# Clearing earlier stages' semaphores inside the linear attention, and a last tile's sums in another order and on another engine

### What is the reference?

```python
# layer 0: x (2, 1024, 512)
xn = layernorm(x)
q, k, v = heads(xn @ qw + qb), heads(xn @ kw + kb), heads(xn @ vw + vb)   # 16 heads of 32
g = sigmoid(heads(xn @ gw + gb))
q, k = elu(rope(q)) + 1, elu(rope(k)) + 1
kv   = einsum('bhncd,bhnce->bhnde', kc, vc)            # chunks of 64 tokens
scum, zcum = cumsum(kv, 2), cumsum(kc.sum(3), 2)       # the running state
out  = g * (q . scum) / (q . zcum + 1e-6)
s    = out @ ow + ob
moe  = shared(xn) + sum of 6 of 32 experts, gated
x    = x + s * silu(moe)
# layer 1
xn = layernorm(x)
x  = x + attention(xn) * silu(ternary_ffn(xn))
```

### Which lines change?

1. The clearing of all semaphores and the barrier behind the linear attention are gone. The semaphores of the routing, the shared experts and the 32 experts are cleared by POOL inside the linear attention, behind its first two groups of gathers. Those of the further experts are cleared, with a barrier, inside the `If`. The others stay taken.
2. For the last tile, `combine` stands ahead of the second chunk's state instead of behind `gate`.
3. `low` of the last tile and `add_x` of the last two tiles move from POOL to DVE, and the moments of tile 5 go ahead of the last output bias.

```diff
@@ linear_attention, gpsimd
             fetch(0)
             fetch(1)
+            nc.clear_and_free_semaphores(m.past)
             pool.wait_ge(loaded, 16 * LOADS)
             sines(0)
...
-            low(NB - 1)
             silu_of(NB - 1)
-            add_x(NB - 2)
-            add_x(NB - 1)
@@ linear_attention, vector
+            def low(j):
+                dve.wait_ge(ao_hi, j + 1)
+                dve.tensor_tensor(aol[:, j % 2], ag[:, :, :], aoh[:, j % 2], ALU.subtract).then_inc(ao_lo, 1)
+
+            def add_x(j):
+                dve.wait_ge(o_biased, j + 1)
+                dve.wait_ge(silu_done, j + 1)
+                dve.tensor_tensor(s[:, j % 2, :], s[:, j % 2, :], silu[:, j % 2, :], ALU.mult).then_inc(o_gated, 1)
+                dve.wait_ge(o_gated, j + 1)
+                dve.wait_ge(x_added, j)
+                dve.tensor_tensor(m.x[:, j, :], m.x[:, j, :], s[:, j % 2, :], ALU.add).then_inc(x_added, 1)
...
+                if j + 1 == NB:
+                    combine(j)
                 state(j, 1)
...
                 if j + 1 == NB:
                     gate(j)
-                combine(j)
+                    low(j)
+                else:
+                    combine(j)
                 if j >= 3:
                     moments_of(j - 3)
+            add_x(NB - 2)
+            moments_of(NB - 3)
             dve.wait_ge(side_used, SIDES)
             dve.tensor_reduce(m.magnitude[:, :], sums[:, :, :], AX.X, ALU.add)
             bias_o(NB - 1)
-            moments_of(NB - 3)
+            add_x(NB - 1)
@@ program
+                shared = len(taken)
                 layer_norm(nc, m, "ln0")
                 route_and_shared(nc, m)
                 experts(nc, m, "ex", range(E), False)
+                m.past = taken[shared:]
...
                 with nc.If(count > 0):
+                    kept = len(taken)
                     experts(nc, m, "fx", range(E, NB_ALL), True)
                     combine_further(nc, m)
+                    nc.clear_and_free_semaphores(taken[kept:])
+                    nc.all_engine_barrier()
                 nc.end_ifs()
             linear_attention(nc, m)
 
-        nc.clear_and_free_semaphores(taken)
-        nc.all_engine_barrier()
```

### What did one profiled run look like?

How to read it: one execution, slowest core, us unless ns; L and a number is a source line. 1 busy time by engine, 2 the same in 40 slices (tenths; PEclk the granted TensorE clock), 3 DMA queues, 4 the chain that set the end, 5 groups by cost and what they waited for, 6 DMA issues and landing times. The chain is left out here.

```text
span 724.5 us, 11521 instructions; the slowest of 8 cores (715.4 to 724.5 us)
## 1 busy us (share of the span) xinstructions
PE 566.8 (78%) x4397; PEld 353.6 (49%) x4397; DVE 506.3 (70%) x744; ACT 340.0 (47%) x448; POOL 274.0 (38%) x223
## 2 busy tenths in 40 slices
PE   0599659999999999588989898670690617869996
PEld 0477347776776777333545454440470314424443
DVE  5599878999886888303499788863897656868413
ACT  1543238887775877204345444452500411145672
POOL 0243474334333320061158999963348311100000
PEclk9999959999999999889999999975596778989998
DMA  7594089999999996263025444421961571010000
GB/s 237 156 307 161 16 210 274 288 320 319 325 323 314 319 320 227 90 160 148 1 90 170 143 146 144 147 92 44 321 246 35 79 81 29 2 61 2 4 2 31
DMA packets 46446, 115.57 MB, mean 160 GB/s; under 512 B 8091, under 2 KB 11803, under 8 KB 42000
## 3 DMA queue, kind: packets, MB, share of 16 engines
q1 hardware_dynamic: 37424, 89.12, 40.4%
q0 software_dynamic: 8960, 25.63, 11.9%
HBM read 97.46 MB, written 20.48 MB: 163 GB/s over the span
## 5 line engine op out<-in xcount | busy, mean ns | idle before, releaser
L651 POOL DMA_INDIRECT ex_xg<-rows_scratch,m_tokens x64 | 75.0, 1172 | 114.2 <-PE bank L789 94.0
L728 DVE SCALAR_TENSOR_TENSOR ex_wl<-m_ex_stage,ex_wh 128x2048 f16<-128x2048 f32 x32 | 73.5, 2298 | 19.9 <-ACT ex_wh L672 19.9
L61 PE MATMUL bank<-ex_xT,ex_wh 128*128 128x256 f16 x256 | 70.9, 277 | 1.3 <-issue 0.8
L63 PE MATMUL bank<-ex_xT,ex_wl 128*128 128x256 f16 x256 | 70.9, 277 | 0.0
L62 PE MATMUL bank<-ex_xT,ex_wh 128*128 128x256 f16 x256 | 70.9, 277 | 0.0
L952 POOL DMA_INDIRECT la_parts<-y_scratch,m_slots x48 | 60.9, 1268 | 12.6 <-issue 12.1
L672 ACT ACTIVATE ex_wh<-m_ex_stage 128x2048 f16<-128x2048 f32 x32 | 60.9, 1902 | 3.6 <-PEq L230 3.6
L1632 DVE TENSOR_REDUCE m_mx<-bank 128x1 f32<-128x512 f32 (+2 forms) x96 | 48.1, 550 | 15.9 <-PE bank L1734 12.6
L1609 ACT ACTIVATE m_stage<-bank 128x1024 f32<-128x1024 f32 (+3 forms) x64 | 41.0, 650 | 20.8 <-PE bank L1753 13.5
L61 PE MATMUL bank<-ex_wh,ex_hh 128*128 128x512 f16 x128 | 48.5, 379 | 0.4 <-DVE ex_hl L744 0.4
L62 PE MATMUL bank<-ex_wl,ex_hh 128*128 128x512 f16 x128 | 48.5, 379 | 0.0
(11 more groups left out here) (284 smaller groups left out, 1509.7 us busy)
## 6 DMA issues: line engine op xcount, KB each, us to landing
m_ex_stage<-in_WE SPq DMA_DIRECT2D x34, 1024.0 KB, 10.8
y_scratch<-ex_y SPq DMA_DIRECT2D x32, 512.0 KB, 9.9
la_side<-in_w1T SPq DMA_DIRECT2D x8, 512.0 KB, 6.3
la_side<-in_w2T SPq DMA_DIRECT2D x8, 512.0 KB, 6.0
m_stage<-in_w1T SPq DMA_DIRECT2D x4, 1024.0 KB, 14.1
m_stage<-in_w2T SPq DMA_DIRECT2D x4, 1024.0 KB, 15.0
m_x<-in_x SPq DMA_DIRECT2D x8, 256.0 KB, 6.0
rows_scratch<-ln_xt SPq DMA_DIRECT2D x8, 256.0 KB, 2.2
```

Of the source, the lines that this page charges most:

```text
L61: pe.matmul(out, w_hi, x_hi, start=start, stop=False, **kw)
L63: return pe.matmul(out, w_lo, x_hi, start=False, stop=stop, **kw)
L651: pool.indirect_dma_start(xg[:, t % XR, :], None, m.rows_dram, bass.IndirectOffsetOnAxis(ap=m.tokens[:, at:at + 1], axis=0), **bound).then ...
L728: dve.scalar_tensor_tensor(wl[:, i % WR, :], stage[:, i % SR, :], WS, wh[:, i % WR, :], ALU.mult, ALU.subtract).then_inc(w_lo, 1)
```

### What were the times without the change?

| | before |
|---|---|
| median of 3 runs | 724.68 us (723.01 to 737.31) |
| profiled execution, its own time | 726.29 us |
| its span, slowest core (core 5) | 724.5 us |
| spans of the 8 cores | 715.4 to 724.5 us |
| PE busy | 566.8 us, 78% |
| DVE busy | 506.3 us, 70% |
| ACT busy | 340.0 us, 47% |
| POOL busy | 274.0 us, 38% |
| granted TensorE clock of core 5 | 0.912 of full |

### What was expected?

The prediction took every engine to wait at the seam behind the linear attention, so savings there come off the end: 724.7 - 5.4 (seam) + 0 (tail) = 719.3, stated as 719.2 us, range 716.0 to 722.5.

### Faster or slower?

About level: a run takes 0.45% less time than it did.

The kernel became a little faster: 723.62 us (median of 20 runs, 720.79 to 784.27) against 727.35 us for the kernel before in 20 runs of its own (723.00 to 775.72). The ratio is 0.9955, with a 95% interval of 0.9936 to 0.9973, which is 3.3 us (2.0 to 4.7). The forecast was 719.2 us from 724.7, a ratio of 0.9924. Some runs on either side fell into a slower state of the chip; the ratio leaves them out.

The account below looks back on a forecast made before the run.

Parts of the forecast that it names:

- I put the tail at 0, give or take 1.5 us: End of the linear attention, last tile: the delayed second state's cost is about paid back by savings on DVE.
- about 5.7 us of later state: Last tile: six expert sums go ahead of the second state, which comes at about 481.8 instead of 476.06.
- a median landing of 5.0 us: Last tile: last gather, issued at 471.13, takes 5.0 us to land, so sums can hardly begin before 476.1.
- 5.67 us of sums: Last tile: DVE no longer has these expert sums between gate and last bias, part of the payback.
- The seam's 5.4 us: Between linear attention and second normalisation: every engine waits, so 5.65 - 0.28 = 5.4 us come off the end.
- another seam of 0.28 us: Between second normalisation and projection, without clearing: DVE's last copy to ACT's first activation, taken as what remains.
- the sums on DVE: Last two tiles' additions of x: DVE does them in half of POOL's time, part of the payback.
- the 4.29 us of idle time: POOL's idle time before the first sine products, in which the moved clearing was taken as hidden.
- The rival: Delayed state costs 5.7 us, clearing delays sine products 2 us: 727.0 us; only slower by over 2% got a chance, 0.02.

### Why was the prediction wrong?

The forecast was 719.2 us, 5.4 us off at the seam and nothing lost in the last tile. The direction was right and the size was not: the ratio came out as 0.9955 (0.9936 to 0.9973) instead of 0.9924.

**The step that failed: "I put the tail at 0, give or take 1.5 us".** From its first state to its last sum of x, the last tile went from 22.9 to 28.3 us, 5.4 us longer. That is the main cause of the small gain: it took back all that the seam gave. The prediction had let about 5.7 us of later state be paid back by what DVE is spared and does faster. What was paid back in the last tile is 0.6 us: with the six expert sums put back to their old place, and all else of the change kept, the tail takes 22.3 us instead of 22.9. From the last tile's first state to the second normalisation the kernel needs 28.6 us before and after. The experiments split this zero:

| part of the change | stretch, from and to | worth |
|---|---|---|
| clearing moved, barrier gone | 28.6 to 26.2 us | -2.4 us |
| low half and last sums of x on DVE, moments of tile 5 earlier | 26.2 to 22.6 us | -3.6 us |
| six expert sums ahead of the second state | 22.6 to 28.6 us | +6.0 us |

**How the early sums cost 6.0 us.** The prediction saw that they delay the second state, but sized the delay as 5.7 us and let it be paid back. It was 8.7 us: the state came 11.7 us behind the first one instead of 2.9. The sums started 7.1 us behind the issue of the last gather, where a median landing of 5.0 us had been taken; the last of the six landed 6.6 us behind its issue in the kernel before already, and 7.1 us in the changed one. And they took 6.64 us instead of 5.67, as more of them had POOL at work beside them. The output projection of tile 6 stands behind that state's products in TensorE's list and waited with them. TensorE stood still for 7.7 us, and then ran that projection at the lower of its two levels for the most part: 4.6 us for its 12 matmuls, 3.2 before (medians of the cores; 4.5 and 3.3 in a second pair of profiles). The Trainium skill says of the clock (TensorE: Matmul & The Clock Gate, Part 1) that its default is the low level, and that activity releases it; the traces agree, with 0.63 us for a matmul behind the pause and 0.38 us for the last ones of the same projection. For the last projection no cost is shown: each core takes either 2.8 or some 4.4 us for it in both kernels. With the same sums right behind the state instead of right ahead of it the stretch is 23.6 us, so 5.0 of the 6.0 us come from the state's delay. The other 1.0 comes with standing ahead of divide and gate; the last projection at the lower clock, 5.0 us there against 3.5 with the sums behind the gate, is part of it and was not separated.

**Why so little was paid back.** The prediction counted 5.67 us of sums taken out from between gate and last bias. In the kernel before they ended at 489.62 us on the slowest core, and TensorE's last projection, on which the last bias waits, at 488.74. They lay beside it, and taking them away could return about a microsecond.

**The seam's 5.4 us were right in size and wrong in cause.** The prediction gave them all to the clearing and the barrier, by comparing 5.65 us with another seam of 0.28 us. The other was the seam between the second normalisation and the projection, which has no clearing. With clearing and barrier alone moved the seam was still 3.3 us. The two seams differed in a second thing: at the short one DVE ends last, at the long one POOL does. POOL's drain at the end of this block ends 3 to 4 us behind its last instruction. Of the 5.65 us, 4.0 were this drain and 1.6 the clearing with its barrier; with those gone the drain was 3.0 us and the rest 0.2. With the clearing left in place and DVE making the last sum, the seam was 2.2 us. Only both together give 0.29 us. So the item that was counted as payback of a microsecond or so, the sums on DVE, was the larger gain: 3.6 us, of which 3.0 at the seam, in the 5.4 that the prediction had already counted.

**The clearing is nearly hidden**, as forecast, though the 4.29 us of idle time were read on one core: on half of the cores of the kernel before, GpSimd had none there, and the sine products start 0.7 us later where that is so. The linear attention ahead of the last tile takes 160 to 161 us with the clearing and without, which is as fine as the cores' spread lets one see.

**Where the measured 3.3 us come from.** Mostly not from the part that was edited. Behind it, 0.4 us are gained in the second normalisation and 1.1 to 1.2 us up to the end, in two profiles of each kernel; the latter is the last output projection, over which TensorE had 0.80 of its clock before and 0.93 after (medians of the last 12 us). No term of the forecast had this; that it brings the total nearer to 719.2 is luck. With the 0 to 0.5 us by which the two pairs of profiles differ in the edited part, that is 1.6 to 1.9 us. The interval of the ratio begins at 2.0 us. The other 1.4 to 1.7 us are not located: the cores' own spread ahead of the last tile, 159 to 165 us for the same work, hides a difference of that size.

**The rival** (727.0 us, late state at full cost and a clearing that delays the sine products by 2 us) was right that the late state is paid at the end (5.7 us there, 6.0 measured) and too high on the clearing (0.7 us on some cores). Like the forecast it gave the whole seam to clearing and barrier.

### What carries over to other kernels?

Work that waits for a DMA should not stand ahead of what another engine waits for, even if the engine is idle there: here one place earlier cost 5.0 us, and for when such work can start, read the last landing of the group (6.6 us before the change) and not the median (5.0). Before work that is moved away is counted as a gain, see what runs beside it: these sums hid behind TensorE's last projection. When two seams are compared for the price of one thing, see which engine ends last at each; where GpSimd's drain does, moving the last small operation to another engine can be worth more than the barrier, here 3.0 us against 2.4. Two parts of a change that cancel look like a change that does nothing: with the six expert sums alone put back, the changed kernel ran at 0.9893 (0.9864 to 0.9923) of before instead of 0.9955 (0.9936 to 0.9973).

### What did the runs show of the hardware?

- GpSimd's end of a block: with GpSimd last, 3.3 us from its last sum to the next stage's first instruction, with nothing but the block's end between them; with VectorE last, 0.29 us. GpSimd's drain there ended 4.0 us behind its last instruction in each profile with the clearing at the seam, and 3.0 us behind it in each with the clearing moved, on all cores. Where the 1.0 us went is open and was not tried. It is not a price of every block: at the end of either normalisation the drain ended 0.1 us behind GpSimd's last instruction. What sets this block apart was not tried either.
- VectorE beside GpSimd: an expert sum takes 0.75 us when GpSimd is idle, and 1.63 us while GpSimd multiplies or adds; GpSimd's sum of x took 1.59 instead of 1.27 us. In the changed kernel VectorE's own sum of x for tile 6 took longer too, beside GpSimd's last product:

```profile
495.90 1.26 POOL L971 TENSOR_TENSOR la_silu<-la_silu,m_acc 128x512 f32<-128x512 f32 x1 [14.40 <-ACT la_silu L1024]
...
496.05 1.66 DVE L1152 TENSOR_TENSOR m_x<-m_x,la_s 128x512 f32<-128x512 f32 x1
```

  Alone the same sum took 0.69 us. The Trainium skill (SBUF — State Buffer, "SBUF: two separate sides") states that the two engines share one pair of ports, and that a VectorE operation with two inputs in SBUF and a GpSimd operation that reads SBUF shut each other out; the trace agrees.
- Range clearing of semaphores is short: the record of the instruction itself is 0.81 us for all of them at the seam, and 0.35 us for those cleared inside the linear attention. From the end of GpSimd's drain to the next stage it is 1.64 us with clearing and barrier, and 0.24 us without.
- Landing of a group of gathers: of six indirect gathers issued one behind the other, the median landed 5.0 us behind its issue and the last one 6.6 us (5.1 and 7.1 us in the changed kernel).
- TensorE's clock far behind an edit can change with it: the last output projection, some 200 us later, had a stretch of the lower clock on 13 of 16 cores of the kernel before and on none of 16 in the two profiles of the changed one. How the edit reaches there is open.
